# Attention and mixture of experts on one core: attention's contexts turned for two head groups at a time, and a new order of work where the experts begin

### What is the reference?

```python
x = x + attention(layernorm(x), w_qkv)      # scores / sqrt(128), softmax over 512 keys, 16 heads of 8
h = layernorm(x)
weights = softmax(h @ gate_w.T)             # the two largest are kept and normalised
gate, up = split(einsum('th,ehq->teq', h, gate_up_proj))
x = x + sum_e(weights[e] * einsum('teq,eqh->teh', silu(gate) * up, down_proj))
```

### What does the change do?

It has two parts. In the first, a context is turned for two head groups at once in every batch but the last: groups 0 and 1 at the place of `turn1`, 2 and 3 at that of `turn3`; `turn0` and `turn2` are left out except in the last batch. The copies of two groups go to two buffers, the eight transposes fill both banks of one PSUM pair, and one reciprocal and one multiplication take them. The second part moves work at attention's end: the layer norm statistics of batches 0 and 1 go from periods 10 and 11 to period 14, those of batches 2 and 3 from periods 12 and 13 to expert slots -26 and -25; a table of moves for the first two groups of batches replaces the one for the second group; the last five negative slots all stand at unit 256; and one small Silu stands behind the last exponential of attention.

```diff
-        "s0 s1 s2 take3 m0 w stats s3",
+        "s0 s1 s2 take3 m0 w stats moments0 s3",
...
-        "s0 m0 s1 s2 w s3 moments",
+        "s0 m0 s1 s2 w s3 moments1",
...
-    EARLY_MOMENTS = 10
+    EARLY_MOMENTS = B - 2
...
-        return [n for n in range(FIRST, LATE) if g == UNITS * B - 11 + (n + 27) // 2]
+        return [n for n in range(FIRST, LATE) if g == min(UNITS * B, UNITS * B - 11 + (n + 27) // 2)]
+
+    def turned(b):
+
+        return range(NG) if b == B - 1 else range(1, NG, 2)
...
-                elif name == "moments" and 0 <= period - EARLY_MOMENTS < 2 * EARLY:
-                    yield name, period - EARLY_MOMENTS, 0
+                elif name[:7] == "moments" and period == EARLY_MOMENTS:
+                    yield "moments", int(name[7:]), 0
...
-                    if 0 <= b < B:
+                    if 0 <= b < B and (name[:4] == "take" or grp in turned(b)):
...
-            SECOND = {-27: -6, -26: -5, -25: -4, -24: -3, -23: -2, -22: -1, -20: 0, -19: 1, -18: 2, -17: 3, -16: 4, -15: 4,
-                      -14: 5, -13: 5, -12: 6, -11: 6, -10: 7, -9: 7, -8: 8, -7: 9, -6: 9}
+            MOVED = ({-31: -37, -29: -27, -27: -25, -26: -24, -25: -23, -24: -22, -23: -21, -22: -20, -20: -18, -19: -17,
+                      -18: -15, -17: -14, -16: -13, -15: -13, -14: -12, -13: -12, -12: -12, -11: -11, -10: -11, -9: -10},
+                     {-56: -26, -55: -26, -53: -25, -52: -25, -47: -22, -45: -21, -43: -20, -41: -18, -31: -12, -29: -11,
+                      -27: -5, -26: -4, -25: -3, -24: 0, -23: 1, -22: 1, -20: 2, -19: 3, -18: 3, -17: 4, -16: 4, -15: 5,
+                      -14: 5, -13: 6, -12: 6, -11: 6, -10: 7, -9: 7, -8: 8, -7: 9, -6: 9})
...
-            ctxT = sb("ctxT", [128, S], FP32, one)
-            inv_sum = sb("inv_sum", [128, NT, GH], FP32, one)
+            ctxT = sb("ctxT", [128, 2, S], FP32, one)
+            inv_sum = sb("inv_sum", [128, NT, 2 * GH], FP32, one)
...
                 def normal_ctx(b, grp):
-                    view = pair_of(("turn", b, grp))[:, 0].rearrange("p (t j i) -> p t j i", t=NT, j=GH)
+                    groups = groups_of(b, grp)
+                    wide = len(groups) * GH
+                    view = pair_of(("turn", b, grp)).rearrange("p r s -> p (r s)")[:, 0:len(groups) * S]
+                    view = view.rearrange("p (t j i) -> p t j i", t=NT, j=wide)
...
-                    nc.vector.reciprocal(inv_sum[:], view[:, :, :, D]).then_inc(inv_done, 1)
+                    nc.vector.reciprocal(inv_sum[:, :, 0:wide], view[:, :, :, D]).then_inc(inv_done, 1)
...
-                        view[:, :, :, 0:D], inv_sum[:].unsqueeze(3).to_broadcast([128, NT, GH, D]),
+                        view[:, :, :, 0:D], inv_sum[:, :, 0:wide].unsqueeze(3).to_broadcast([128, NT, wide, D]),
...
-                    if b is not None and b >= 2 * EARLY:
+                    if b is not None and b >= GROUP:
                         stats(b)
...
-                    nc.scalar.copy(ctxT[:], pv_ps[:]).then_inc(ctxT_done, 1)
+                    nc.scalar.copy(ctxT[:, grp % 2], pv_ps[:]).then_inc(ctxT_done, 1)
...
+                        if g == UNITS * B - 1 and k % GH == GH - 1:
+                            act.wait_ge(minus_half_done, 1)
+                            nc.scalar.activation(silu_first[:], minus_half[:], ACT.Silu)
...
                     for t in range(NT):
-                        last = nc.tensor.transpose(pair_of(("turn", b, grp))[:, 0, t * 128:(t + 1) * 128],
-                                                   ctxT[:, t * 128:(t + 1) * 128], ident[:])
+                        for i, one_of in enumerate(groups):
+                            n = len(groups) * t + i
+                            last = nc.tensor.transpose(where[:, n * 128:(n + 1) * 128],
+                                                       ctxT[:, one_of % 2, t * 128:(t + 1) * 128], ident[:])
```

More of the change, by code:

```diff
@@ L139, in attention_moe_kernel @@
     pair_at = {job: n for n, job in enumerate(job for job in jobs() if job[0] in ("max", "turn"))}
+    turn_at = {job: n for n, job in enumerate(job for job in pair_at if job[0] == "turn")}
     halves_of, newest = {}, 1
@@ L209, in attention_moe_kernel @@
             w_qk = sb("w_qk", [128, 2, H], FP32, one)
+            silu_first = sb("silu_first", [128, 2 * NT], FP32, one)
             ident_bf = sb("ident_bf", [128, 128], BF16, one)
@@ L258, in attention_moe_kernel @@
             route_all = [tile.rearrange("p (e s) -> p e s", e=E) for tile in route_all]
-            yT = ctxT
+            yT = ctxT[:, 0]
             out_sb = probs[:].rearrange("p i j s -> p (i j) s")
@@ L393, in pair_of, with groups_of, reader_of @@
                 return pair_ps[:, 0 if late else pair_at[job] % 2]
+            def groups_of(b, grp):
+                return [grp] if b == B - 1 else [grp - 1, grp]
+            def reader_of(b, grp):
+                return "turn", b, next(last for last in turned(b) if grp in groups_of(b, last))
             def wait_pair(pe, job):
@@ L402, in group_at @@
             def group_at(n, offset):
-                if offset in SECOND and n == SECOND[offset]:
-                    return 1
+                for j, moved in enumerate(MOVED):
+                    if offset in moved and n == moved[offset]:
+                        return j
                 j, rest = divmod(n - offset, SPAN)
-                return j if rest == 0 and 0 <= j < B // GROUP and not (j == 1 and offset in SECOND) else None
+                kept = not (0 <= j < len(MOVED) and offset in MOVED[j])
+                return j if rest == 0 and 0 <= j < B // GROUP and kept else None
             def batch_in(n, offsets):
@@ L737, in normal_ctx @@
                     n = pair_at["turn", b, grp]
-                    view = pair_of(("turn", b, grp))[:, 0].rearrange("p (t j i) -> p t j i", t=NT, j=GH)
+                    groups = groups_of(b, grp)
+                    wide = len(groups) * GH
+                    view = pair_of(("turn", b, grp)).rearrange("p r s -> p (r s)")[:, 0:len(groups) * S]
+                    view = view.rearrange("p (t j i) -> p t j i", t=NT, j=wide)
                     dve.wait_ge(pair_ready, n + 1)
                     dve.wait_ge(pair_taken, n)
-                    nc.vector.reciprocal(inv_sum[:], view[:, :, :, D]).then_inc(inv_done, 1)
-                    dve.wait_ge(inv_done, NG * b + grp + 1)
-                    if grp == 0 and b >= 2:
+                    nc.vector.reciprocal(inv_sum[:, :, 0:wide], view[:, :, :, D]).then_inc(inv_done, 1)
+                    dve.wait_ge(inv_done, turn_at["turn", b, grp] + 1)
+                    if groups[0] == 0 and b >= 2:
                         dve.wait_ge(x1_done, b - 1)
+                    columns = slice(groups[0] * GH * D, (grp + 1) * GH * D)
                     nc.vector.tensor_tensor(
-                        ctx_out[:, b % 2].rearrange("p t (g j i) -> p t g j i", g=NG, j=GH)[:, :, grp],
-                        view[:, :, :, 0:D], inv_sum[:].unsqueeze(3).to_broadcast([128, NT, GH, D]),
+                        ctx_out[:, b % 2, :, columns].rearrange("p t (j i) -> p t j i", i=D),
+                        view[:, :, :, 0:D], inv_sum[:, :, 0:wide].unsqueeze(3).to_broadcast([128, NT, wide, D]),
                         ALU.mult).then_inc(pair_taken, 1)
@@ L948, in take_context @@
                     act.wait_ge(pv_done, UNITS * b + NT * (grp + 1))
-                    if NG * b + grp > 0:
-                        last = ("turn", b, grp - 1) if grp > 0 else ("turn", b - 1, NG - 1)
-                        act.wait_ge(pair_ready, pair_at[last] + 1)
-                    nc.scalar.copy(ctxT[:], pv_ps[:]).then_inc(ctxT_done, 1)
+                    if NG * b + grp >= 2:
+                        act.wait_ge(pair_ready, pair_at[reader_of(*divmod(NG * b + grp - 2, NG))] + 1)
+                    nc.scalar.copy(ctxT[:, grp % 2], pv_ps[:]).then_inc(ctxT_done, 1)
                 def take_side(kind, b, k):
@@ L1018, in expert_slot @@
                             act.wait_ge(pair_ready, len(pair_at))
-                        nc.scalar.copy(yT[:], y_ps).then_inc(yT_done, 1)
+                        nc.scalar.copy(yT, y_ps).then_inc(yT_done, 1)
                     m = n - 1
@@ L1134, in turn_context @@
                     wait_pair(pe, ("turn", b, grp))
+                    groups = groups_of(b, grp)
+                    where = pair_of(("turn", b, grp)).rearrange("p r s -> p (r s)")
                     for t in range(NT):
-                        last = nc.tensor.transpose(pair_of(("turn", b, grp))[:, 0, t * 128:(t + 1) * 128],
-                                                   ctxT[:, t * 128:(t + 1) * 128], ident[:])
+                        for i, one_of in enumerate(groups):
+                            n = len(groups) * t + i
+                            last = nc.tensor.transpose(where[:, n * 128:(n + 1) * 128],
```

(1 more changed line is left out.)

### What does the profiler show before the change?

The page is one execution under the profiler, slowest core; times in us unless marked ns, Lnnn a source line. Parts: engine busy times, 40 slices in busy tenths (PEclk is TensorE's granted clock), DMA queues, the critical chain, the costliest instruction groups (busy, mean ns, idle before and its releaser), DMA issues.

```text
span 1060.1 us, 18839 instructions
## 1 busy us (share of the span) xinstructions
PE 1005.4 (95%) x6086; PEld 452.1 (43%) x6086; DVE 918.1 (87%) x1436; ACT 806.0 (76%) x1555; POOL 444.2 (42%) x543
## 2 busy tenths in 40 slices
PE   2699999999999999999999999988999999999998
PEld 1123222333332223323323223222577788788786
DVE  3989999999999999999999998995488888877865
ACT  1078888888888888898888888888657666766654
POOL 5333242754323434333243332012266656655564
PEclk8589999999999999999999999999899999999999
DMA  5353552442534516425254252300431441343140
GB/s 131 85 100 77 126 128 62 101 99 56 112 86 86 113 52 121 84 59 113 62 112 93 50 103 75 58 12 2 161 145 38 179 171 52 139 170 126 66 179 20
DMA packets 72338, 100.85 MB, mean 95 GB/s; under 512 B 9712, under 2 KB 61680, under 8 KB 70192
## 3 DMA queue, kind: packets, MB, share of 16 engines
q1 hardware_dynamic: 71536, 98.93, 37.0%
q10 hardware_dynamic: 704, 0.72, 0.2%
HBM read 69.47 MB, written 30.15 MB: 94 GB/s over the span
## 4 chain that ended last, share of the span: by engine, by line
PE 80%; DVE 13%; issue 2%; POOL 2%; ACT 1%; DMA 1%; SPq 0%; ACTq 0%; DVEq 0%; POOLq 0%
PE pv_ps L1176 21%; PE ring_ps L1164 15%; PE pair_ps L1151 10%; DVE neg_max L757 9%; PE ring_ps L1183 4%; PE ring_ps L1185 4%; PE ring_ps L1184 4%; PE pv_ps L1256 3%; PE pv_ps L1258 3%; PE pv_ps L1257 3%; PE pair_ps L1136 3%; PE ring_ps L1120 2%; PE pair_ps L1183 1%; PE pair_ps L1185 1%; PE pair_ps L1184 1%
## 5 line engine op out<-in xcount | busy, mean ns | idle before, releaser
L757 DVE TENSOR_REDUCE neg_max<-pair_ps 128x2 f32<-128x1024 f32 x512 | 597.9, 1218 | 32.0 <-PE pair_ps L1151 27.2
L1076 ACT ACTIVATE probs<-ring_ps 128x512 f32<-128x512 f32 x1024 | 537.7, 603 | 94.2 <-PE ring_ps L1164 81.7
L1164 PE MATMUL ring_ps<-rows_all 50*128 50x512 bf16 x1024 | 281.7, 387 | 3.8 <-ACT probs L1076 1.6
L1176 PE MATMUL pv_ps<-probs,v_all 128*32 128x512 f32 x2048 | 276.9, 613 | 1.3 <-ACT ctxT L952 0.7
L1151 PE MATMUL pair_ps<-rows_all 48*128 48x512 bf16 x1024 | 232.1, 394 | 28.1 <-DVE neg_max L757 15.1
L1164 PEld LDWEIGHTS ring_ps<-rows_all 50*128 50x128 bf16 x1024 | 74.8, 94 | 268.2 <-ACT probs L1076 199.0
L615 POOL TENSOR_TENSOR gate_wgt<-gate_act,rows_all 128x512 f32<-128x512 f32 x88 | 113.4, 1291 | 108.5 <-ACT gate_act L1031 108.3
L678 POOL CAST max_split<-neg_max 128x32 bf16<-128x32 f32 x32 | 6.7, 210 | 263.9 <-DVE neg_max L757 263.9
L1151 PEld LDWEIGHTS pair_ps<-rows_all 48*128 48x128 bf16 x1024 | 52.7, 94 | 123.5 <-DVE neg_max L757 69.6
L1031 ACT ACTIVATE gate_act<-ring_ps 128x512 f32<-128x512 f32 x128 | 77.2, 603 | 13.2 <-PE ring_ps L1185 13.0
L1183 PE MATMUL ring_ps<-xnT_hi,w_gu_hi 128*128 128x512 f32 x192 | 80.6, 420 | 2.6 <-DVE hidden_lo L905 2.6
(11 more groups left out here) (133 smaller groups left out, 1320.0 us busy)
## 6 DMA issues: line engine op xcount, KB each, us to landing
rows_all<-route_scratch SPq DMA_DIRECT2D x11, 1536.0 KB, 11.5
q_scratch<-q_split SPq DMA_DIRECT2D x96, 128.0 KB, 2.4
rows_all<-q_scratch SPq DMA_DIRECT2D x62, 192.0 KB, 5.2
rows_all<-k_scratch SPq DMA_DIRECT2D x62, 192.0 KB, 5.8
k_scratch<-k_split SPq DMA_DIRECT2D x92, 128.0 KB, 2.4
v_all<-route_scratch SPq DMA_DIRECT2D x5, 1536.0 KB, 8.6
rows_all<-route_scratch SPq DMA_DIRECT2D x11, 512.0 KB, 8.2
xin<-n_L_attn_embeddings_dram SPq DMA_DIRECT2D x16, 256.0 KB, 8.6
```

Source lines behind the costliest of these rows:

```text
L757: nc.vector.reduce_max(neg_max[:, half, :, pair, t], pair_of(("max", b, n)), AX.X, negate=True).then_inc(pair_taken, 1)
L1076: nc.scalar.activation(probs[:, g % 2, k % GH], slot(("score", b, k)), ACT.Exp, scale=SCALE).then_inc(probs_done, 1)
L1164: nc.tensor.matmul(slot(("score", b, GH * u + j)), k_rows[b % 2][rows, pair, t * 128:(t + 1) * 128], q_rows[b % 2][rows, pair, :], start=T ...
L1176: last = nc.tensor.matmul(pv_ps[32 * j:32 * j + 32, :], v_ext[b % 2][:, t, GH * grp + j], probs[:, u % 2, j], start=t == 0, stop=t == NT - 1)
```

### How fast was the old version?

| what | us |
|---|---|
| median of 3 runs | 1061.06 (1057.38 to 1062.21) |
| the profiled execution | 1061.89 |
| its span in the trace | 1060.1 |
| PE busy in the span | 1005.4 (95%) |
| DVE busy | 918.1 (87%) |
| ACT busy | 806.0 (76%) |
| POOL busy | 444.2 (42%) |
| DVE row maxima (L757), first and last start | 25.1, 713.4 |
| the last transpose of a context (L1136), start | 755.1 |

### What happened to the run time?

Slower: a run takes 1.4% more time than it did.

| | before | changed |
|---|---|---|
| median of 4 runs, us | 1059.22 (1056.86 to 1062.21) | 1075.18 (1073.73 to 1076.53) |
| span of the profiled execution, us | 1060.1 | 1073.6 |
| DVE busy, us | 918.1 (87%) | 910.7 (85%) |
| ACT busy, us | 806.0 (76%) | 810.1 (75%) |
| PE busy, us | 1005.4 (95%) | 1004.8 (94%) |

The changed kernel takes 1.014 times the time of before (95% interval 1.0101 to 1.018): slower by some 15 us, although VectorE does 7.4 us less work.

What follows compares the result with a forecast made beforehand. The prediction took VectorE, the fullest engine through most of attention, as the bound, with TensorE and ScalarE nearly full. Gains of 9 us (wide turns), 2 (statistics) and 4 (attention's end) made 1061 - 15 = 1046 us, between 1034 and 1058.

Steps and rivals of the forecast that it cites:

- VectorE was not the bound: Through most of attention, VectorE was taken as fullest, busy 189.4 of 200 us, with in-order TensorE waiting for it.
- The term that was mis-sized: Attention batches: wider, fewer turns were to win 0.6 us a batch, 9 us over 15 batches.
- VectorE's saving: Reciprocals and multiplications of a batch, halved in number at twice the width: 1.2 us a batch at most, waits included.
- The strongest way to the other side: Eight transposes idle VectorE and ScalarE 0.6 us net at 30 turns; later second group stalls first experts: 1068 us; slower 0.08.
- The statistics: Layer norm statistics of two batches leave attention's full stretch: some 3 us with the aggregations, counted as 2 us won.
- Attention's end: At 730 to 750 us no engine is full; fewer routing stalls and Silu's table loaded earlier may give 4 us.

### Why was the prediction wrong?

The prediction added up 15 us won: 9 from the wide turns, 2 from the statistics and 4 at attention's end. Measured are some 15 us lost.

**VectorE was not the bound.** This is the step that failed. The prediction took VectorE, the fullest engine beside TensorE (189.4 of 200 us busy; TensorE 195.6 in the same row), for the one that sets a batch's time, and supported it with the waits of TensorE's weight loads: 30.7 us in 400 us for the last maximum. But weight loads overlap the matmuls, and the matmuls for the maxima stood idle for 4.2 us in these 400 us, 2.8 of it for a maximum (kernel before, 200 to 600 us: busy, mean ns, idle before and releaser):

```profile
L1151 PE MATMUL pair_ps<-rows_all 48*128 48x512 bf16 x594 | 131.7, 382 | 4.2 <-DVE neg_max L757 2.8
```

The runs contradict the step outright. With half of all turns left out in batches 2 to 14, on TensorE and on VectorE, VectorE was busy 39.4 us in each of batches 4 to 8 where it had been 40.5, TensorE 41.7 where it had been 42.4, and a batch still took 42.74 us. The Trainium skill, "Perfetto Trace Analysis", section "Identifying the Most-Contended Engine", says to find the bottleneck by occupancy and to work first on the engine that has most of it (TensorE it judges by other measures than its matmuls' busy time). By that rule VectorE comes before ScalarE here; the measurement differs, and decides: VectorE's busy share fell by 3% and the batch grew by 1.9%.

What does set the time of these units, as the traces read, is TensorE's order, with ScalarE close behind it. In batches 4 to 8 of the kernel before (226.90 to 440.61 us) TensorE's matmuls are busy 212.18 of 213.71 us, and in the chain of work that ended last the maxima of VectorE hold 5.5% of this stretch and matmuls at least 91.8%. The loop that ties the two engines is a score, its exponential, then the product with V, and a ring of three score buffers between them. TensorE works in its order, so where it has a wait in this loop, a turn that fits into it is free. TensorE in the unit from which `turn0` was taken shows it. Before the change (timeline of one batch: start, us, engine, line, what, times, and in brackets the idle time before and what ended it):

```profile
333.36 0.39 PE L1164 MATMUL ring_ps<-rows_all 50*128 50x512 bf16 x2
333.68 0.66 PE L1136 MATMUL pair_ps<-ident,ctxT 128*128 128x128 f32 x4
334.27 0.56 PE L1164 MATMUL ring_ps<-rows_all 50*128 50x512 bf16 x2
```

And with the change, in the same unit of the same batch:

```profile
336.03 0.60 PE L1194 MATMUL ring_ps<-rows_all 50*128 50x512 bf16 x3
337.10 0.39 PE L1194 MATMUL ring_ps<-rows_all 50*128 50x512 bf16 x1 [0.47 <-ACT probs L1099]
```

The four transposes are gone, and in their place TensorE waits 0.47 us for an exponential to free a ring buffer. Units 7 and 8 (counted from 0), between which it stands, take 3.25 and 2.80 us with it and without it. That the ring is the limit there is read from this wait; no run took work off ScalarE to test it.

**The term that was mis-sized, in sign too.** The prediction counted 0.6 us won in a batch; 0.81 us were lost. This is the main cause of the measured outcome: with the wide turns alone the kernel took 1.0102 times the time of before, 0.81 us more in each of batches 4 to 8. The main reason is that eight transposes in one piece are longer than the wait that they fill: 0.58 of the 0.81 us go when four of the eight are left out, and the other 0.23 when VectorE's work is made narrow again. In unit 11, that of `turn1`, TensorE had this order before the change:

```profile
340.71 0.39 PE L1164 MATMUL ring_ps<-rows_all 50*128 50x512 bf16 x2
341.03 0.66 PE L1136 MATMUL pair_ps<-ident,ctxT 128*128 128x128 f32 x4
341.62 0.39 PE L1164 MATMUL ring_ps<-rows_all 50*128 50x512 bf16 x1
```

With the change it has this:

```profile
343.38 0.39 PE L1194 MATMUL ring_ps<-rows_all 50*128 50x512 bf16 x2
343.69 1.09 PE L1166 MATMUL pair_ps<-ident,ctxT 128*128 128x128 f32 x8
344.72 0.39 PE L1194 MATMUL ring_ps<-rows_all 50*128 50x512 bf16 x1
```

ScalarE had run four exponentials in one go here before:

```profile
341.13 2.07 ACT L1076 ACTIVATE probs<-ring_ps 128x512 f32<-128x512 f32 x4 [0.33 <-PE ring_ps L1164]
```

With the change it has a gap in their midst:

```profile
343.80 1.08 ACT L1099 ACTIVATE probs<-ring_ps 128x512 f32<-128x512 f32 x2 [0.33 <-PE ring_ps L1194]
345.14 1.08 ACT L1099 ACTIVATE probs<-ring_ps 128x512 f32<-128x512 f32 x2 [0.26 <-PE ring_ps L1194]
346.68 0.60 ACT L1099 ACTIVATE probs<-ring_ps 128x512 f32<-128x512 f32 x1 [0.45 <-PE ring_ps L1194]
```

The turn grew from 0.66 to 1.09 us and the unit from 2.44 to 2.88: 0.43 and 0.44 us, so it is paid in full. With only four of the eight transposes done and VectorE's work as wide as ever, unit 11 was back at 2.44 us. In unit 2, that of `turn3`, the wider turn costs 0.38 us more, of which 0.14 go with the transposes and 0.23 with VectorE's width. Moving the wide turns to the places of the two that had been free did not help (43.62 us a batch): there, too, a turn of eight cost 0.5 us where one of four had cost nothing. That the places differ in slack was my own explanation at first, and it fell with this run: at all four places a turn of four costs 0 to 0.11 us and one of eight 0.49 to 0.55. The size of the piece remains.

**VectorE's saving was itself too large.** The estimate for a reciprocal of 32 columns was 275 ns, which no row gave; it took 358. The wide multiplication was put at 432 ns, from an addition's row, and took 424. And the wait before a reciprocal went from 0.19 to 0.56 us (7.1 us over 37, 10.0 over 18), since VectorE now waits for eight transposes. Of the 1.2 us that a batch was to save on VectorE, 3.1 - 2.7 = 0.4 us are left (four reciprocals, multiplications and waits before, two now).

**The strongest way to the other side had the cause.** It named idle time of VectorE and ScalarE behind the eight transposes, gave it 0.6 us net at each of 30 turns, and added the first experts' stall on the later second group; measured are 0.41 us a turn net, and a stall there. Its 1068 us does not follow from its terms: 30 times 0.6 us on 1061 make 1079, and 1073 less the 6 us counted for the statistics and attention's end. It was stated and given too little weight.

**The statistics** were rightly seen as a gain: with the moves alone batches 10 to 13 together got 4.2 us shorter, and batch 14 got 1.07 us longer. That nets 3.1 us; 2 had been counted. In the changed kernel, with wide turns and statistics together, batch 14 grew by 4.3 us. The wide turns alone lengthen it by 0.9 us and the moves alone by 1.07; the other 2.4 us come with a granted clock at 1.2 GHz for 6.8 us after a wait of TensorE of 1.5 us. With the second group's steps put back, wide turns and statistics as in the change, the same wait and the same fall came again; the moves alone had the wait in the same place and no fall of the clock. What else it took is open.

**Attention's end** was to give 4 us. The part named with it came true: Silu's table, 1.28 us, now loads right behind the last exponential, and from that to the first gate it takes 3.6 instead of 6.4 us. How much of this the table gives and how much the moved steps was not separated, and the clock counts here as well: the stretch took 6.3 us with the wide turns alone, where it ran in part at 0.5, but 4.5 us with the wide turns at other places, without any of these moves and at the full clock. Behind the first gate, the steps of the second group stand later among the first experts than before. From the first to the eleventh gate 7.5 us were lost, with the moves alone as with the whole change. VectorE's timeline behind the first gate of the changed kernel has one of the stalls:

```profile
765.28 0.70 DVE L934 TENSOR_TENSOR ring_ps<-ring_ps,gate_wgt 128x512 f32<-128x512 f32 x1 [1.33 <-PE ring_ps L1215]
768.67 0.69 DVE L835 TENSOR_TENSOR xnT_lo<-pair_ps,xnT_hi 128x512 fp32r<-128x512 f32 x1 [2.69 <-ACT xnT_hi L1081]
769.27 0.68 DVE L929 TENSOR_TENSOR hidden_lo<-ring_ps,hidden_hi 128x512 fp32r<-128x512 f32 x1
```

The busy times by stretch around this stall (from:to, length, busy PE, PEld, DVE, ACT and POOL, granted clock, DMA share, GB/s):

```profile
766.00:770.00 4.00, 2.06 (x12) 1.44 (x11) 1.33 (x3) 2.42 (x5) 2.21 (x4) 1.00 0.61 253
770.00:774.00 4.00, 4.00 (x14) 3.23 (x14) 2.10 (x5) 2.09 (x5) 1.28 (x1) 0.57 0.00 0
```

VectorE stands 2.69 us before the low part of batch 3's transposed input, whose copy ScalarE makes behind other work, and the experts' next step is queued behind it. TensorE is busy 2.06 of 4 us meanwhile, and then its mean clock is 0.57 for 4 us. Putting the second group's steps back to their former places brought the time from the second to the eleventh gate back to 24.7 us (24.1 before, 29.8 with the change). But it brought other stalls up to the second gate, and the kernel took 1.0158 times the time of before in all. So which of the moves costs the 7.5 us was not isolated.

### What carries over to other kernels?

A full engine is not the bound until taking work away from it shortens a period. Read TensorE's waits from its matmuls, not from its weight loads, which run ahead of them, and ask what a wait turns into when its filler is taken away. Work that an in-order engine does in small pieces can be free because each piece fits into a wait; here merging pieces saved nothing on the pieces removed and paid for all that stuck out of the wait. Where a change consists of two parts, their sum has to be read by stretch: here one part's gain (2.4 to 2.8 us before the first gate) stood right beside its own loss (7.5 us behind it).

### What did the runs show of the hardware?

A reciprocal on VectorE reading PSUM with a stride took 257 ns for 16 columns and 358 ns for 32, 6.3 ns a column, while the multiplication went from 291 ns for 128 columns to 424 ns for 256, 1.0 ns a column: the cost of a narrow operation is no guide to a wider one of another kind. The granted clock fell to 1.2 GHz for 6.8 us after an idle time of TensorE of 1.50 us in the changed kernel and of 1.51 us with the second group's steps put back, and did not fall after 1.51 us at the same place with the moves alone. In 400 us of the kernel before, TensorE's weight loads for the maxima were idle for 54.9 us and the matmuls that they serve for 4.2 us. In batches 4 to 8, all at the full clock, the same unit of different batches agrees to 0.01 us in every kernel traced here, so that 0.05 us can be read from a trace.
